# Dealing a chunk's rows in DRAM in steps of sixteen, in an NHWC group-convolution block on eight cores

## The chip, the cores and the metric

The program runs on all eight NeuronCores of one Trainium2 chip. Each core works on four of the 32 images, and no data passes between cores. The metric is device microseconds of the slowest core, as the median of several executions. A profile of one execution comes with it: for each core it holds the start and the duration of every instruction and of every DMA packet.

## The reference

The reference is one ShuffleNet-like block on `x` of shape (32, 56, 56, 512) in float32: a grouped 1x1 convolution from 512 to 128 channels, batch norm and ReLU, a channel shuffle, a depthwise 3x3 convolution, two batch norms, a grouped 1x1 convolution back to 512 channels, batch norm, the residual and a ReLU.

```python
h = group_conv1x1(x, w1, b1)                    # 8 groups, 64 -> 16 channels each
h = jax.nn.relu(bn(h, ...1))
h = channel_shuffle(h, G)
h = bn(depthwise3x3(h, dw_w, dw_b), ...2)
h = bn(h, ...3)
h = bn(group_conv1x1(h, w2, b2), ...4)          # 8 groups, 16 -> 64 channels each
return jax.nn.relu(x + h)
```

Input and output are 205.5 MB each for the chip, 25.7 MB each for a core.

## The kernel before, in words

**Chunks.** A core's four images are cut into 18 chunks of image rows: 14 full chunks of 14 rows (784 pixels) and four half chunks of 7 rows (two at the very start and two at the very end). Channels lie on the 128 partitions, four channel blocks (`KC = 4`) side by side, so a full chunk is 128 partitions x 3136 float32, 1568 KB, and 12,544 bytes of each partition. The host lays `x` out so that a chunk is one contiguous piece of DRAM, 128 rows, row p for partition p. The output is laid out likewise and put back in order on the host.

**Compute.** For every chunk TensorE makes the first convolution (L491, `conv1`, 32 output partitions per matmul), ScalarE applies batch norm and ReLU into `r_sb` (L345), ScalarE or VectorE writes the centre tap of the depthwise convolution (L355 or L428), and VectorE adds eight more taps (L440). TensorE makes the second convolution (L503, `conv2`) into PSUM that ScalarE has seeded with the residual (L365), and ScalarE applies the last ReLU from PSUM back into the chunk's own place in `x_sb` (L371). The output is stored from there. The order of TensorE's and ScalarE's work is the list `TURNS`.

**Transfers.** All DMAs are issued by SyncE (SP) on one queue, in this order: the constants (L267), loads of chunks 0 to 14 (`load`, L260), stores of chunks 0 to 3 (`store`, L265), loads of chunks 15 to 17, which wait until the chunks whose place they take have been stored (L259), and the stores of chunks 4 to 17. A store waits for ScalarE's last ReLU of its part (`out_ready`, L264). Chunks 0 to 8 are stored in one DMA each, chunks 9 to 16 in two halves of the columns, and the last chunk in four quarters. That is 18 loads, 29 stores and one DMA for constants. In the end SP waits for all stores (L281). The two sides of every load and store come from two helpers: `on_chip` names 128 partitions of `x_sb`, and `dram` (L214 to L217) names 128 rows of the chunk's piece of DRAM, and of each row the columns wanted.

Of the kernel before, what the change touches and what calls it, by code (L numbers as in the profile page):

```python
# [11 lines left out]
P = 128  # L12
IMAGES, H, W, C = 32, 56, 56, 512
# [32 lines left out]
PAIRS = 4  # L46
SEEDS_AHEAD = 2
STORES_FIRST = 4

LEADS = [3] * 6 + [4] * 2 + [5] * 2 + [6] * 5 + [4, 3, 3]  # L50
R_BEFORE = [0, 1]
# [18 lines left out]
def pixels(c):  # L70

    return (CHUNKS[c][2] - CHUNKS[c][1]) * W


def first_pixel(c):
    return CHUNKS[c][0] * H * W + CHUNKS[c][1] * W
# [80 lines left out]
def build(nc, x, consts, out):  # L157
    ctx = ExitStack()
    with ctx:
# [53 lines left out]

        def dram(buf, c, lo=0, hi=KC):  # L214

            whole = buf[first_pixel(c) * C:(first_pixel(c) + pixels(c)) * C].rearrange("(p f) -> p f", p=P)
            return whole[:, lo * pixels(c):hi * pixels(c)]  # L217

        def on_chip(c, lo=0, hi=KC):
            return x_sb[:, PLACE[c] + lo * pixels(c):PLACE[c] + hi * pixels(c)]  # L220
# [34 lines left out]
        @block.sync  # L255
        def _(sp):
            def load(c):
                for b in displaced(c):
                    sp.wait_ge(stored[b], 16 * len(store_parts(b)))  # L259
                sp.dma_start(on_chip(c), dram(x, c)).then_inc(loaded[c], 16)  # L260

            def store(c):
                for lo, hi in store_parts(c):
                    sp.wait_ge(out_ready, c * KC + hi)  # L264
                    sp.dma_start(dram(out, c, lo, hi), on_chip(c, lo, hi)).then_inc(stored[c], 16)  # L265

            sp.dma_start(const_sb[:, :], consts).then_inc(consts_in, 16)  # L267
            load(0)
            load(1)
            load(2)  # L270
            for c in range(3, RESIDENT - 1):
                load(c)
            sp.wait_ge(w2_ready, 1)
            load(RESIDENT - 1)
            for c in range(N_CHUNKS):
                store(c)
                if c == STORES_FIRST - 1:
                    for late in range(RESIDENT, N_CHUNKS):
                        load(late)
            for c in range(N_CHUNKS):  # L280
                sp.wait_ge(stored[c], 16 * len(store_parts(c)))  # L281
# [289 lines left out]
```

## Time and profile before

| | |
|---|---|
| median of 2 runs | 161.29 us (161.28 to 161.31) |
| the profiled execution, its own time | 160.2 us |
| its span on the slowest core, first to last instruction | 158.5 us (157.1 to 158.5 over the eight cores) |
| outside the span | 1.7 us |
| busy in the span: TensorE, VectorE, ScalarE, GpSimd | 81%, 80%, 80%, 5% |
| DMA packets of the SP queue | 6912, 51.50 MB |

How to read it: the eight cores do the same work on other images, and their spans lie within 1.4 us, so one core stands for all. The busy shares of three compute engines are nearly the same, so no engine's share alone says what ends the span. The profile also gives, for every stretch of time, the mean busy share of the core's sixteen DMA engines and the rate in GB/s that they moved together. The rows below are of core 5, one of the two cores with the longest span.

### The profile page before, as it was taken

Reading aid. Unit: us, or ns where it says so; the run is one execution under the profiler, and the core shown is the slowest. Engines: PE = TensorE matmul, PEld = TensorE weight load, DVE = VectorE, ACT = ScalarE, POOL = GpSimd, SP = SyncE. Lnnn points to the kernel's source line nnn. Section 1 sums busy time; section 2 is a strip of 40 time slices with the busy share of each in tenths; the row PEclk is TensorE's granted clock in tenths of the full one; section 3 lists DMA queues with packets and bytes.
Section 4 is the critical chain, followed back from the end, with each engine's and each line's share of the span. In section 5 each row is a group of like instructions: output and inputs, shape, how many; then the busy total and the mean of one; then the engine's idle time right before and its main releaser. Section 6 shows DMA issues by size and latency. Waiting matters only on the chain.

```text
span 158.5 us, 1639 instructions; the slowest of 8 cores (157.1 to 158.5 us)
## 1 busy us (share of the span) xinstructions
PE 128.9 (81%) x528; PEld 55.8 (35%) x528; DVE 126.1 (80%) x136; ACT 126.6 (80%) x172; POOL 7.8 (5%) x30
## 2 busy tenths in 40 slices
PE   6271987799889795799999959999999999989200
PEld 2010432335334251444453525544444434433000
DVE  0509789999999999999999999999999999800000
ACT  3033299989999999189999995999999999999300
POOL 4284000000000000000000000000000000000000
PEclk9999999999999999699999995999999999999855
DMA  4999999999999999999999999999999999999992
GB/s 86 230 336 348 333 320 339 337 364 317 344 350 329 352 318 352 352 348 434 364 206 231 354 244 386 413 348 355 348 344 342 338 359 350 353 355 350 360 347 89
DMA packets 6919, 51.59 MB, mean 326 GB/s; under 512 B 768, under 2 KB 1408, under 8 KB 4224
## 3 DMA queue, kind: packets, MB, share of 16 engines
q1 hardware_dynamic: 6912, 51.50, 96.8%
q8 instruction: 4, 0.07, 0.2%
q14 instruction: 3, 0.02, 0.0%
HBM read 25.81 MB, written 25.69 MB: 325 GB/s over the span
## 4 chain that ended last, share of the span: by engine, by line
DVE 38%; ACT 22%; issue 16%; DMA 9%; PE 8%; SPq 1%; DVEq 0%; ACTq 0%
DVE s_sb L440 36%; ACT ps L365 12%; DMA x_sb<-x 9%; ACT x_sb L371 8%; PE ps L503 6%; PE ps L491 2%; ACT r_sb L345 2%; DVE s_sb L428 1%; ACT s_sb L355 1%; SPq L260 1%; SPq L267 0%; DVEq L447 0%; ACTq L364 0%
## 5 line engine op out<-in xcount | busy, mean ns | idle before, releaser
L440 DVE SCALAR_TENSOR_TENSOR s_sb<-r_sb,const_sb,s_sb 128x770 f32<-128x770 f32 (+11 forms) x112 | 118.9, 1123 | 7.7 <-ACT s_sb L355 5.3
L503 PE MATMUL ps<-s_sb,w_sb 128*128 128x392 f32 x256 | 97.7, 524 | 8.4 <-DVE s_sb L440 4.5
L503 PEld LDWEIGHTS ps<-s_sb,w_sb 128*128 128x128 f32 x256 | 46.4, 195 | 60.2 <-ACT ps L365 18.6
L365 ACT ACTIVATE ps<-x_sb,work_sb 128x784 f32<-128x784 f32 (+1 forms) x72 | 65.3, 907 | 0.0
L371 ACT ACTIVATE x_sb<-ps 128x784 f32<-128x784 f32 (+1 forms) x72 | 56.9, 809 | 6.2 <-PE ps L503 6.2
L491 PE MATMUL ps<-x_sb,const_sb 128*32 128x392 f32 x256 | 27.5, 544 | 8.9 <-DMA x_sb<-x 8.9
L345 ACT ACTIVATE r_sb<-ps,work_sb 128x784 f32<-128x784 f32 (+1 forms) x18 | 17.2, 957 | 12.4 <-PE ps L491 12.4
L491 PEld LDWEIGHTS ps<-x_sb,const_sb 128*32 128x32 f32 x256 | 6.8, 114 | 26.7 <-issue 16.1
L355 ACT ACTIVATE s_sb<-r_sb,work_sb,const_sb 128x784 f32<-128x784 f32 (+2 forms) x7 | 8.0, 1138 | 0.2
L428 DVE TENSOR_SCALAR s_sb<-r_sb,const_sb,work_sb 128x784 f32<-128x784 f32 (+2 forms) x7 | 5.2, 741 | 0.0
L510 PE MATMUL ps<-s_sb 1*128 1x512 bf16 x8 | 3.6, 626 | 1.4 <-POOL s_sb L296 1.4
L401 DVE TENSOR_SCALAR sq_in<-const_sb 128x7 f32<-128x7 f32 x1 | 0.2, 170 | 3.7 <-DMA const_sb<-consts 3.7
L324 POOL TENSOR_SCALAR x_sb<-x_sb,work_sb 128x128 f32<-128x128 f32 x4 | 2.4, 619 | 0.1
L510 PEld LDWEIGHTS ps<-s_sb 1*128 1x128 bf16 x8 | 1.0, 136 | 3.0 <-issue 1.7
L481 PEld LDWEIGHTS ps<-x_sb 128*128 128x128 f32 x8 | 1.6, 300 | 1.3 <-issue 1.3
L332 ACT ACT_TABLE_LOAD x1 | 1.3, 1283 | 0.8 <-PEq L557 0.8
L481 PE MATMUL ps<-x_sb 128*128 128x128 f32 x8 | 1.8, 393 | 0.0
L332 ACT ACTIVATE sq_out<-sq_in 128x7 f32<-128x7 f32 x1 | 0.2, 207 | 1.8 <-DVE sq_in L401 1.8
L321 POOL COPY x_sb<-const_sb 64x16 f32<-64x16 f32 x8 | 1.6, 194 | 0.5
L336 ACT COPY w_sb<-ps 128x512 f32<-128x512 f32 x1 | 0.6, 575 | 0.0
L296 POOL MEMSET s_sb<- 1x512 bf16 x1 | 0.5, 514 | 0.3 <-POOLq L557 0.3
L327 POOL TENSOR_TENSOR work_sb<-work_sb,const_sb 128x4 f32<-128x4 f32 x1 | 0.5, 522 | 0.1
(28 smaller groups left out, 6.0 us busy)
## 6 DMA issues: line engine op xcount, KB each, us to landing
x_sb<-x SPq DMA_DIRECT2D x14, 1568.0 KB, 36.0
out<-x_sb SPq DMA_DIRECT2D x16, 784.0 KB, 19.1
out<-x_sb SPq DMA_DIRECT2D x7, 1568.0 KB, 27.6
x_sb<-x SPq DMA_DIRECT2D x4, 784.0 KB, 11.0
out<-x_sb SPq DMA_DIRECT2D x2, 392.0 KB, 10.2
out<-x_sb SPq DMA_DIRECT2D x4, 196.0 KB, 8.5
const_sb<-consts SPq DMA_DIRECT2D x1, 117.5 KB, 2.9
```

The lines of the kernel that those rows point to most:

```text
L321: nc.gpsimd.tensor_copy(dst[:, :, at:at + 2], w2_dense[half, k]).then_inc(tables, 1)
L324: nc.gpsimd.tensor_scalar(diagonal[:, k], ident, scale4[:, k:k + 1], None, ALU.mult)\
L345: nc.scalar.activation(by_bank(r_rows(image, lo, hi)), pair(t), ACT.Relu, bias=bias1, scale=scale1).then_inc(r_ready, 1)
L355: nc.scalar.activation(s_of_group(g), r_rows(*group_rows(g)), ACT.Identity, bias=beta, scale=tap_column(0, 0)).then_inc(centred_act, 1)
L365: nc.scalar.activation(pair(t), by_bank(on_chip(c, k, k + 1)), ACT.Identity, bias=bias4[:, k:k + 1]).then_inc(seeded, 1)
L371: nc.scalar.activation(by_bank(on_chip(c, k, k + 1)), pair(t), ACT.Relu).then_inc(out_ready, 1)
L428: nc.vector.tensor_scalar(s_of_group(g), r_rows(*group_rows(g)), tap_column(0, 0), beta, ALU.mult, ALU.add).then_inc(centred_dve, 1)
L440: nc.vector.scalar_tensor_tensor(dst, rows(r_rows(image, lo + dr, hi + dr), dc), tap_column(dr, dc), dst, ALU.mult, ALU.add).then_inc(done, 1)
L481: last = nc.tensor.matmul(ps[:, 2 * (t % PAIRS), k * P:(k + 1) * P], w2_wide[:, k * P:(k + 1) * P], diagonal[:, k], start=(k == 0), stop=T ...
L491: last = nc.tensor.matmul(bank(t, h)[2 * MID * k:2 * MID * (k + 1)], w1_sb[:, k], x_sb[:, at:at + HALF], start=True, stop=True)
L503: last = nc.tensor.matmul(bank(t, h), w2_sb[:, k * P:(k + 1) * P], s_of(c, h * HALF, (h + 1) * HALF), start=False, stop=True, skip_group_c ...
L510: nc.tensor.matmul(ps[:, b], zeros[0:1, 0:P], zeros[:, :], start=True, stop=True).then_inc(banks_open, 1)
```

## The change

The 128 rows of a chunk's piece of DRAM are dealt to the partitions in another order. Before, row p belonged to partition p. Now the piece is read as 8 groups (b) of 16 rows (a), and row 16 b + a belongs to partition 8 a + b: sixteen neighbouring rows in DRAM belong to sixteen different blocks of eight partitions. The host permutes input and output to match, outside the timed program. `dram` names the DRAM side with three dimensions (a, b, columns), the on-chip side stays 128 partitions. The length of a row, the bytes and the number of DMAs stay as they were; constants are loaded as before.

```diff
+SHARES = 16
...
-            whole = buf[first_pixel(c) * C:(first_pixel(c) + pixels(c)) * C].rearrange("(p f) -> p f", p=P)
-            return whole[:, lo * pixels(c):hi * pixels(c)]
+            whole = buf[first_pixel(c) * C:(first_pixel(c) + pixels(c)) * C].rearrange("(b a f) -> a b f", a=SHARES, b=P // SHARES)
+            return whole[:, :, lo * pixels(c):hi * pixels(c)]
...
-        chunks = [x_cores[core, first_pixel(c):first_pixel(c) + pixels(c)].transpose(2, 1, 0).reshape(-1)
+        chunks = [x_cores[core, first_pixel(c):first_pixel(c) + pixels(c)].transpose(2, 1, 0)
+                  .reshape(SHARES, P // SHARES, -1).transpose(1, 0, 2).reshape(-1)
...
+            part = part.reshape(P // SHARES, SHARES, -1).transpose(1, 0, 2)
```

No instruction moves on any engine. What changes is the shape that SP's DMAs carry. Here are SP's rows from the first loads to the stores of full chunks, of before (-) and of the change (+); each shows the side that is written, `x_sb` for a load and `out` for a store, as its dimensions.

```order
-L260 DMA x_sb<-x 128x1568 x2
-L260 DMA x_sb<-x 128x3136 x13
-L265 DMA out<-x_sb 128x1568 x2
-L265 DMA out<-x_sb 128x3136 x2
...
+L261 DMA x_sb<-x 128x1x1568 x2
+L261 DMA x_sb<-x 128x1x3136 x13
+L266 DMA out<-x_sb 16x8x1568 x2
+L266 DMA out<-x_sb 16x8x3136 x2
```

The order and the counts are the same. On the DRAM side the outermost dimension was 128 and is now 16, with 8 rows inside each; on the partition side it stays 128.

## Rows read from the trace of the kernel before

**Rows 1.** Busy time by stretch; the last columns: DMA engines' busy share, GB/s.

```profile
core 5: us, PE busy (x) PEld busy (x) DVE busy (x) ACT busy (x) POOL busy (x), PEclk, DMA share, GB/s
0.00:4.00 4.00, 2.64 (x7) 0.96 (x8) 0.23 (x2) 1.46 (x2) 1.87 (x10) 1.00 0.43 77
4.00:16.00 12.00, 4.09 (x23) 0.54 (x25) 6.96 (x24) 2.82 (x5) 5.94 (x21) 1.00 1.00 305
16.00:71.00 55.00, 47.48 (x262) 19.72 (x264) 52.37 (x48) 48.85 (x65) 0.00 (x0) 1.00 0.99 340
71.00:75.00 4.00, 4.00 (x19) 2.18 (x12) 4.00 (x3) 4.00 (x6) 0.00 (x0) 1.00 1.03 433
79.00:87.00 8.00, 7.47 (x34) 3.79 (x35) 7.86 (x6) 7.36 (x11) 0.00 (x0) 1.00 1.01 221
103.00:151.00 48.00, 45.17 (x145) 19.70 (x143) 34.70 (x44) 46.16 (x67) 0.00 (x0) 1.00 1.01 350
151.00:158.00 7.00, 0.00 (x0) 0.00 (x0) 0.00 (x0) 0.00 (x0) 0.00 (x0) 0.57 0.59 207
```

**Rows 2.** The DMA view: packets, the SP queue, and issues with median us to landing.

```profile
DMA packets 6919, 51.59 MB, mean 326 GB/s; under 512 B 768, under 2 KB 1408, under 8 KB 4224
q1 hardware_dynamic: 6912, 51.50, 96.6%
x_sb<-x SPq DMA_DIRECT2D x14, 1568.0 KB, 35.4
out<-x_sb SPq DMA_DIRECT2D x16, 784.0 KB, 17.7
out<-x_sb SPq DMA_DIRECT2D x7, 1568.0 KB, 28.2
out<-x_sb SPq DMA_DIRECT2D x4, 196.0 KB, 6.9
const_sb<-consts SPq DMA_DIRECT2D x1, 117.5 KB, 2.8
```

**Rows 3.** Waits of SP's queue: who was waited for, us in total, times, longest.

```profile
SPq L265 <- ACT x_sb L371: 79.7, 25, 9.2
SPq L259 <- DMA out<-x_sb: 23.7, 1, 23.7
```

**Rows 4.** The store line on SP: issue ns min/median/max, first and last start in us.

```profile
L265 SPq DMA_DIRECT2D out<-x_sb x29: 332/332/5275, 27.8 to 149.4; - x29
```

**Rows 5.** The chain that ended last, its start: start us, us, what.

```profile
1.23 0.42 SPq L260
...
2.17 13.72 DMA x_sb<-x
15.89 0.04 issue
15.93 2.89 PE ps L491 x16
```

**Rows 6.** The same chain, its last piece on an engine.

```profile
148.87 0.50 ACT x_sb L371
```

## The prediction

> **What bounds the kernel now.** I read the busy time by stretch first [rows 1]. After a start of 4 us the sixteen DMA engines are busy for the whole of the work: their share is 0.99 to 1.03 in every row from 4 to 151 us. What differs is the rate. It is 340 GB/s while loads run alone (16 to 71 us), 350 GB/s while stores run alone (103 to 151 us), 433 GB/s where the last loads and the first stores meet (71 to 75 us), and 221 GB/s from 79 to 87 us. So a busy DMA engine can move 433 / 16 = 27.1 GB/s, and it can also be busy all the time at half of that. Second, the DMA view [rows 2]: 51.59 MB at a mean of 326 GB/s are all of the 158.5 us, and the SP queue's packets take 96.6% of the sixteen engines' span. A store of 784 KB lands 17.7 us after its issue and a full one 28.2 us after, where the constants, alone on the queue, need 2.8 us: each transfer stands in a line of earlier ones. Third, SP's waits [rows 3]: it waits 79.7 us for ScalarE's output before it issues stores, but since a line of 17 us lies behind each issue, the engines don't run dry.
>
> Compute lies close behind. VectorE is busy 52.37 of 55 us from 16 to 71 us, ScalarE 46.16 of 48 us from 103 to 151 us [rows 1]. The chain of waits begins with 13.72 us for the first loads [rows 5] and has its last engine instruction end at 148.87 + 0.50 = 149.4 us [rows 6]; 9.1 us of the span lie behind it. So transfers and compute are nearly in balance: a faster queue gains only what is left before 16 us and behind 149.4 us, and a slower one shows in full.
>
> **The change part by part.** The host's permutation is outside the timed program. Compute instructions are untouched. Bytes, DMA counts and contiguous rows (12,544 bytes for a full chunk) are as before, so the 6912 packets of [rows 2] stay 6912.
>
> *Issue.* Each of 47 DMAs has one more dimension. Issuing costs 332 ns at the median [rows 4]. If it cost nothing more, the sum is unchanged; if it doubled, 47 x 0.33 = 15.5 us of SP's time would lie under the line of 17.7 us that stands behind it [rows 2], and only the first load and the last store would show it, 2 x 0.33 = 0.7 us. I take 0.
>
> *Order of addresses in DRAM.* Engines that move in step now work on neighbouring rows instead of distant ones. The rows don't show what that is worth. It lies between nothing and the best rate shown, 433 instead of 340 to 350 GB/s; I take nothing, since the two long stretches of loads alone and of stores alone are alike within 3% and look like a ceiling of their own. The other end is the first rival.
>
> *Which engine moves which partitions.* This is the term that I believe decides. The outermost dimension of the DRAM side falls from 128 to 16. A transfer that is cut into sixteen shares along it can now be cut in one way only: share a is one step of 16, which is partitions 8 a to 8 a + 7. With 128 on both sides, any sixteenth of the partitions could be a share. The 433 GB/s of [rows 1] show that in the old cut all sixteen engines could run at 27.1 GB/s at once, so none stood in another's way at the on-chip memory. For the new cut no row shows this. Price it as doors into on-chip memory of 27.1 GB/s each, one per engine in the old cut, where two of the new shares meet for half of their rows at one door and for the other half at another. Two engines of a pair that go in step then share one door while the other is idle: 433 / 2 = 217 GB/s, which is close to the 221 GB/s that the stretch 79 to 87 us shows for busy engines. If one is d rows ahead (0 to 4), four rows take 8 - d row times instead of 4. With d anywhere between 0 and 4 that is 6 on the mean, so 433 x 4 / 6 = 289 GB/s. Fair sharing leaves d as it is, so only chance moves it, and I take the mean. A transfer is done when its slowest share is: the pair that is last may average d = 1.8 rather than 2, which is 6.2 / 6 = 1.033 of the time (an estimate).
>
> The Trainium skill bears on this term in two places. "SBUF — State Buffer", section "Door 1: The DMA port swizzle", has DMA ports of 27.2 GB/s, each serving partitions 4 n to 4 n + 3 and the four that lie 32 above; by it, shares four blocks apart meet at the same two ports. "DMA: Bandwidth & Descriptors", section "The descriptor swizzle", states that a 128-partition transfer is dealt so that each engine writes one port only. By those figures the ceiling without meeting is 435 GB/s, which the 433 of the trace bears out, and the mean with meeting 290.
>
> *The sum,* on the profiled execution. The first 4 us move 77 x 4 = 0.31 MB and stay. The other 51.28 MB at 289 GB/s take 177.4 us, times 1.033 is 183.3 us. In the last row, 151 to 158 us, the engines are busy 0.59 and move 207 x 7 = 1.45 MB, which would take 5.0 us at 289: 2.0 us of running out stay. Together 4 + 183.3 + 2.0 = 189.3 us of span; 1.7 us lie outside, 191.0 us beside 160.2. The median before is 1.1 us above its profiled execution, so I forecast 192 us. Compute, at 149.4 us now, gets its loads later and stays behind the queue: TensorE's wait for loads at L491 is what grows first, then VectorE's for ScalarE's `r_sb`, and the 221 GB/s stretch is no longer an exception. The bounds of this case: 217 GB/s throughout gives 4 + 51.28 / 0.2165 + 2 = 242.9 us, 245 us with what lies outside; engines that meet a quarter as often as at random, d = 3.5 or 385 GB/s, leave nothing to see under the present ceiling.
>
> **The rivals.**
>
> *Faster: the DRAM order lifts the ceiling.* If neighbouring rows let loads run at 433 instead of 305 GB/s before 16 us [rows 1], the 11.9 us from 4 us to the end of the first wait [rows 5] carry 3.6 MB, which then take 8.4 us: 3.5 us saved. After that VectorE and ScalarE fill 95% of their stretches, and the rest of the gain in rate goes into waiting for them. At the end the line in front of the last stores is shorter: the 196 KB stores land in 6.9 us, the constants alone in 2.8 [rows 2], some 2 us of it to save. 160.2 - 5.5 = 154.7, 156 us against the median. It decides if loads alone run above 340 GB/s by more than the first wait needs. For it speaks that 433 is reached at all; against it that 340 and 350 hold steadily for 103 us.
>
> *No change: the ceiling is elsewhere, and the shares don't meet or don't change.* Then 340 and 350 GB/s stay, with 160.2 us profiled and 161.3 us median. For it speak the even rates of loads and stores, and that a meeting costs nothing as long as the meeting engines keep up 21 of their 27 GB/s. "HBM Reference", section "Specifications (TRN2)", of the Trainium skill gives 358 GB/s of memory for each core when two share it; the 340 to 350 of the trace lie 2 to 5% under it. The transfers could also be dealt as before whatever the dimensions say; then it is the same case.
>
> *Slower to the full extent: the pairs stay in step.* All engines start each transfer from one queue, and fair sharing does not part them. 245 us, as worked out. Against it speaks that chance delays of single packets part them, since a mean rate of 340 under a peak of 433 means that many packets take longer than the best.
>
> **How the numbers follow.** Shares that meet, anywhere from 170 to 242 us: 0.70, most likely 192 us. In step to the end: 0.05, 245 us. No change: 0.14, 161 us. Faster: 0.11, 156 us. The range is 158 to 242 us: it leaves out the faster case and the extreme one, 0.16 together, and has to reach to 158 because without the unchanged case it would hold only 0.70. The likeliest case's own range is 170 to 242 us. About 2% is what a measurement of this kernel can tell from no change. Slower by over 2% (above 164.5 us) is 0.75, within 2% 0.14, faster 0.11.
>
> **What the changed profile would show.** If I am right, the DMA engines stay busy at a share near 1, 6912 packets of 51.50 MB take more time each, and the two long stretches fall to between 250 and 310 GB/s, loads and stores alike; the issue line still reads near 332 ns; VectorE and ScalarE show new waits, led by TensorE's wait for loads at L491 and so at ScalarE's L345, and the span ends with the stores. If loads and stores keep 340 and 350 GB/s, the door term is nil. If the stores fall and the loads don't, or the reverse, the doors bind one direction only. If rates rise and VectorE's busy share in its stretch is unchanged, the faster rival holds. The forecast is wrong above all if two shares never meet at one place, or if the engines part so far that they seldom meet.

## The result, and the profile after

The changed kernel takes 198.16 us (median of 11 runs, 197.12 to 199.64) where the kernel before takes 160.91 us (median of 10 runs, 160.48 to 161.41): a ratio of 1.2315, with a 95% interval of 1.2283 to 1.2346. The forecast was 192 us, and slower. The total is near, but two terms of the sum were wrong, in opposite directions. The profile shows both. (All times are of executions in the faster of the two states that this program shows; one of the four executions of the first experiment fell in the slower state and is left out.)

First the busy time by stretch of the changed kernel, with the columns of [rows 1]; it is core 6, the slowest, and its span is 196.6 us.

```profile
core 6: us, PE busy (x) PEld busy (x) DVE busy (x) ACT busy (x) POOL busy (x), PEclk, DMA share, GB/s
4.00:16.00 12.00, 4.02 (x19) 0.47 (x17) 4.73 (x19) 2.40 (x4) 5.39 (x20) 1.00 1.02 229
16.00:71.00 55.00, 34.50 (x165) 13.35 (x166) 37.75 (x41) 30.92 (x44) 0.00 (x0) 0.91 1.01 217
71.00:104.00 33.00, 28.64 (x135) 12.52 (x134) 31.44 (x19) 26.40 (x33) 0.00 (x0) 0.90 1.01 221
104.00:112.00 8.00, 8.00 (x36) 3.79 (x35) 8.00 (x6) 8.00 (x11) 0.00 (x0) 1.00 0.99 334
112.00:136.00 24.00, 21.20 (x71) 9.69 (x70) 23.68 (x22) 21.84 (x29) 0.00 (x0) 1.00 1.01 251
136.00:190.00 54.00, 34.89 (x104) 14.68 (x102) 20.26 (x30) 35.83 (x54) 0.00 (x0) 0.85 1.01 356
190.00:197.00 7.00, 0.00 (x0) 0.00 (x0) 0.00 (x0) 0.00 (x0) 0.00 (x0) 0.50 0.57 207
```

The DMA engines are busy from 4 to 190 us, as before. Loads alone run at 217 to 221 GB/s from 16 to 104 us, where they ran at 340 until 71 us. That is half of the 433 GB/s of [rows 1]. Stores alone run at 356 GB/s, as fast as the 350 of before. So the loss is all in the loads. The fifteen loads that are issued first hold two half chunks and 13 full ones, 14 x 1.606 = 22.5 MB: 66 us at 340 GB/s and 103 us at 219, which is 37 us more (36.5 unrounded). The medians differ by 37.3 us.

The DMA view and two lines of SP's queue answer to [rows 2 to 4].

```profile
q1 hardware_dynamic: 6912, 51.50, 98.2%
x_sb<-x SPq DMA_DIRECT2D x14, 1568.0 KB, 54.6
out<-x_sb SPq DMA_DIRECT2D x16, 784.0 KB, 31.8
```

```profile
SPq L260 <- DMA out<-x_sb: 37.9, 1, 37.9
```

```profile
L266 SPq DMA_DIRECT2D out<-x_sb x29: 537/1777/14567, 37.0 to 179.3; - x29
```

Packets and bytes are the same. A full load lands 54.6 us after its issue instead of 35.4. Issuing a store takes at least 537 ns instead of 332 [rows 4], and 1777 ns at the median. The median rises with the slow loads and not with the form: old stores behind new loads show 332 and 1978 ns, new stores behind old loads 538 and 539 ns (the first two experiments). It costs nothing here: the DMA share is 0.99 to 1.02 from 4 to 190 us. The wait before the late loads (L260 now, L259 in [rows 3]) grows from 23.7 to 37.9 us.

Then the waits of the compute engines (us in total, times, longest), of before and then of the change, and the three longest pieces of the new chain of waits (start us, us, what).

```profile
ACT r_sb L345 <- PE ps L491: 12.9, 6, 5.6
PE ps L491 <- DMA x_sb<-x: 9.0, 4, 3.5
DVE s_sb L440 <- ACT s_sb L355: 4.9, 2, 4.5
```

```profile
ACT r_sb L346 <- PE ps L492: 40.1, 10, 7.8
PE ps L492 <- DMA x_sb<-x: 33.2, 9, 5.9
DVE s_sb L441 <- ACT s_sb L356: 19.6, 5, 9.1
DVE s_sb L441 <- ACT r_sb L346: 10.2, 5, 4.5
```

```profile
5.67 44.70 DMA x_sb<-x
...
75.00 37.91 another core or an unknown queue
...
113.00 18.38 DMA x_sb<-x
```

TensorE waits 33.2 us for loads where it waited 9.0, ScalarE 40.1 us for TensorE's first convolution, VectorE 29.8 us for ScalarE. The chain that had 13.72 us of loads in front [rows 5] now holds 44.70 us of them, and 18.38 us for the first of the late ones. The profile names no releaser for the 37.91 us between them; they are as long as SP's wait at L260, in which the late loads wait for the first stores to land, and those stand behind the loads on the queue.

### The profile page after: what moved, and what is told of

Its sections match the earlier page's. It is cut to its first block, busy times and chain, and to the rows that moved or that the text cites. A ratio compares the mean times of both kernels' runs of the same rounds, so it can differ in the third digit from the quotient of the medians.

```text
span 196.6 us, 1639 instructions; the slowest of 8 cores (192.0 to 196.6 us)
## 1 busy us (share of the span) xinstructions
PE 133.9 (68%) x528; PEld 55.5 (28%) x528; DVE 126.4 (64%) x136; ACT 126.9 (65%) x172; POOL 7.4 (4%) x30
## 3 DMA queue, kind: packets, MB, share of 16 engines
q1 hardware_dynamic: 6912, 51.50, 98.2%
## 4 chain that ended last, share of the span: by engine, by line
DMA 32%; another core or an unknown queue 21%; ACT 15%; PE 10%; issue 6%; SPq 3%; ACTq 0%
DMA x_sb<-x 32%; ACT ps L366 9%; PE ps L504 6%; ACT x_sb L372 5%; PE ps L492 4%; SPq L261 2%; ACT s_sb L356 0%; SPq L266 0%; ACT r_sb L346 0%; SPq L268 0%; ACTq L365 0%; ACTq L345 0%; SPq L260 0%
## 5 line engine op out<-in xcount | busy, mean ns | idle before, releaser
L492 PE MATMUL ps<-x_sb,const_sb 128*32 128x392 f32 x256 | 31.8, 619 | 33.4 <-DMA x_sb<-x 33.2
L346 ACT ACTIVATE r_sb<-ps,work_sb 128x784 f32<-128x784 f32 (+1 forms) x18 | 17.1, 952 | 40.1 <-PE ps L492 40.1
L492 PEld LDWEIGHTS ps<-x_sb,const_sb 128*32 128x32 f32 x256 | 7.3, 123 | 53.1 <-DMA x_sb<-x 37.0
L299 POOL MEMSET x_sb<- 128x512 f32 x1 | 0.5, 521 | 0.0
## 6 DMA issues: line engine op xcount, KB each, us to landing
x_sb<-x SPq DMA_DIRECT2D x14, 1568.0 KB, 54.6
out<-x_sb SPq DMA_DIRECT2D x2, 392.0 KB, 22.5
```

Source lines behind the costliest of these rows:

```text
L346: nc.scalar.activation(by_bank(r_rows(image, lo, hi)), pair(t), ACT.Relu, bias=bias1, scale=scale1).then_inc(r_ready, 1)
L492: last = nc.tensor.matmul(bank(t, h)[2 * MID * k:2 * MID * (k + 1)], w1_sb[:, k], x_sb[:, at:at + HALF], start=True, stop=True)
```

## The experiments

**One direction at a time.** The first pair of runs gives the new form to one direction alone.

```diff
# loads alone: stores name 128 rows again
-                    sp.dma_start(dram(out, c, lo, hi), on_chip(c, lo, hi)).then_inc(stored[c], 16)
+                    sp.dma_start(dram_old(out, c, lo, hi), on_chip(c, lo, hi)).then_inc(stored[c], 16)
...
# stores alone: loads name 128 rows again
-                sp.dma_start(on_chip(c), dram(x, c)).then_inc(loaded[c], 16)
+                sp.dma_start(on_chip(c), dram_old(x, c)).then_inc(loaded[c], 16)
```

> Only the loads take the new form; the stores name 128 rows as before. Theory (loads alone pay: two shares meet at one way into on-chip memory): loads alone stay near 218 GB/s, 198 us, within 2% of the changed kernel. Rival (both directions pay, and the stores' part is hidden in the changed kernel's stretches): under 190 us.

Measured: 198.82 us (median of three runs), ratio to before 1.2352 (1.2281 to 1.2422).

> Only the stores take the new form. Theory (loads alone pay): loads alone at 340 GB/s, stores alone at 350 GB/s, 161 us within 2%. The forecast's own term (289 GB/s in both directions): 25.7 MB of stores take 89 instead of 73 us, so about 177 us.

Measured: 160.63 us, ratio 1.0001 (0.9978 to 1.0023). The stretches of the run with new stores:

```profile
16.00:71.00 55.00, 48.32 (x248) 20.74 (x240) 52.66 (x48) 48.04 (x64) 0.00 (x0) 0.97 1.00 338
103.00:151.00 48.00, 43.18 (x139) 18.56 (x137) 34.06 (x44) 44.18 (x65) 0.00 (x0) 0.99 1.01 350
```

In this kernel loads carry the whole loss, and the new stores run at the old 350 GB/s. The forecast's term for stores falls.

**The cut or the order in DRAM.** The change does two things at once: it cuts the transfers into blocks of eight partitions, and it puts neighbouring rows of DRAM under the sixteen engines. The next two runs part them. The first cuts 16 x 8 but keeps the old order of the rows (a gap keeps the dimensions apart); the second deals the rows to 32 blocks of four.

```diff
# 16 x 8, old order, loads alone
+            size = pixels(c) * C + SHARES * GAP
+            at = first_pixel(c) * C + c * SHARES * GAP
+            return buf[at:at + size].rearrange("(a r) -> a r", a=SHARES)[:, 0:size // SHARES - GAP]\
+                .rearrange("a (b f) -> a b f", b=P // SHARES)
...
# 32 x 4
-SHARES = 16
+SHARES = 32
```

> Loads name 16 x 8 rows, but the rows lie in DRAM in the old order, with 512 bytes left free after every eight so that the two dimensions stay apart; stores as before. Theory (the cut into blocks of eight partitions): loads alone near 218 GB/s, 198 us. Rival (sixteen engines on neighbouring rows of DRAM slow each other): distant rows again, so 340 GB/s and 161 us.

Measured: 198.67 us, ratio 1.2361 (1.2323 to 1.2400), with loads alone at 216 GB/s:

```profile
16.00:71.00 55.00, 36.58 (x168) 14.42 (x168) 35.96 (x38) 31.44 (x43) 0.00 (x0) 0.88 1.01 216
```

> The same change with 32 in place of 16: rows in DRAM are dealt to 32 blocks of four partitions, for loads and stores, so neighbouring rows still belong to different blocks, but a share need not be eight partitions in a row. Theory (the cut): no two shares need meet, loads 340 GB/s, 161 us within 2%. Rival (neighbouring rows in DRAM): near 218 GB/s and 198 us. If the order in DRAM helps by itself, below 158 us.

Measured: 161.84 us, ratio 1.0063 (1.0042 to 1.0085). Its two stretches of loads and of stores alone:

```profile
16.00:71.00 55.00, 46.47 (x242) 19.69 (x243) 51.92 (x49) 46.05 (x62) 0.00 (x0) 0.97 1.00 339
103.00:151.00 48.00, 45.63 (x146) 19.77 (x144) 36.29 (x46) 46.63 (x68) 0.00 (x0) 1.00 1.01 352
```

The cut does it. Without neighbouring rows the loss is complete, and with neighbouring rows but another cut there is none. The order in DRAM gains nothing either: 339 against 340 GB/s for loads, and a time 0.6% longer. (Which partitions an engine takes is read off the dimensions here and below; no view names the engines.)

**Each cut by itself.** Ten transfers ahead of the kernel before, each alone on the queue; the program waits for each to land before it issues the next. `rows(x, c, a, b)` names a shares of b rows in chunk c's piece of DRAM, dealt as in the change.

```diff
+            alone(1, sp.dma_start(on_chip(13)[0:32], rows(x, 13, 4, 8)))
+            alone(2, sp.dma_start(on_chip(12)[0:32], rows(x, 12, 8, 4)))
+            alone(3, sp.dma_start(on_chip(11)[0:64], rows(x, 11, 8, 8)))
...
+            alone(9, sp.dma_start(rows(out, 9, 16, 8), on_chip(9)))
+            alone(10, sp.dma_start(dram(out, 8), on_chip(8)))
```

> The kernel before, with ten transfers ahead of it, each alone on the queue (the next is issued when it has landed), rows of 12.5 KB. At 27.1 GB/s a row takes 0.46 us, and about 2 us pass at the ends. Loads: 4 shares of 8 rows on 32 partitions; 8 shares of 4 rows on the same 32 partitions; 8 shares of 8 rows on 64 partitions; 16 shares of 4 rows on 64 partitions; 16 shares of 8 rows (the change); the old 128 rows. Theory (shares that meet at a door halve, others don't): 5.7, 3.9, 9.4, 5.7, 9.4 and 5.7 us. Rival (a share of eight neighbouring partitions is slow by itself, met or not): 9.4 us for the first too. Rival (the number of engines at work counts): the first three alike per row. Stores: 4 x 8, 8 x 8, 16 x 8 and old: theory 5.7, 9.4, 9.4 and 5.7 us.

SP's timeline on core 4 (start us, us, engine, line). From one start to the next is the time of one transfer, from issue to landing. L276 to L281 are the six loads in the order of the expectation, L282 to L285 the four stores.

```profile
0.80 0.85 SPq L276 DMA_DIRECT2D x_sb<-x  x1
7.74 0.71 SPq L277 DMA_DIRECT2D x_sb<-x  x1
13.03 0.62 SPq L278 DMA_DIRECT2D x_sb<-x  x1
24.19 0.60 SPq L279 DMA_DIRECT2D x_sb<-x  x1
30.48 0.56 SPq L280 DMA_DIRECT2D x_sb<-x  x1
41.33 0.36 SPq L281 DMA_DIRECT2D x_sb<-x  x1
48.10 0.71 SPq L282 DMA_DIRECT2D out<-x_sb  x1
54.06 0.66 SPq L283 DMA_DIRECT2D out<-x_sb  x1
63.07 0.58 SPq L284 DMA_DIRECT2D out<-x_sb  x1
72.07 0.35 SPq L285 DMA_DIRECT2D out<-x_sb  x1
77.71 0.35 SPq L286 DMA_DIRECT2D const_sb<-consts  x1
```

Loads: 6.94, 5.29, 11.16, 6.29, 10.85 and 6.77 us. Four shares of eight rows take hardly longer than the old 128 rows (6.94 against 6.77), so a block of eight partitions is not slow by itself. Eight such shares take 11.16 us and sixteen 10.85: the loss needs shares that lie four blocks, 32 partitions, apart. The old cut moves the same 128 rows as the last and loses nothing. The eight cores agree: eight shares take 9.56 to 11.16 us, four take 6.00 to 6.97. The stores show it as well: 5.96 us for four shares, 9.01 and 9.00 for eight and sixteen, 5.64 for the old cut. So doors bind in both directions when a transfer begins in step. (The whole kernel took 235.44 us with these transfers in front, and 220.29 us with those of the last run below; neither says anything about the change.) The fixed part of about 2 us was too small for loads, where it is some 3. The rule of the Trainium skill that the prediction named ("SBUF — State Buffer", "Door 1: The DMA port swizzle": four partitions and the four that lie 32 above share a port) fits all ten within 0.7 us, by an estimate of 0.46 us a row and 3.1 us at the ends of a load, 2 us at those of a store.

**Are stores spared, or out of step?** Stores in step pay in that run, and stores in the kernel do not. Two runs make the store of each chunk begin in step: from chunk 5 on, SP waits until the chunk before it has been stored. One has new stores, one old.

```diff
+                if c > STORES_FIRST:
+                    sp.wait_ge(stored[c - 1], 16 * len(store_parts(c - 1)))
```

> Stores alone take the new form, and from chunk 5 on a store is issued only when the chunk before it has been stored, so that all sixteen engines begin each store in step. Theory (going out of on-chip memory the doors don't bind): a full store of 1568 KB lands as fast as in the same kernel with old stores, about 1.6 MB / 433 = 3.7 us and some 2 us more. Rival (stores share doors too and were only out of step): 1.6 MB / 217 = 7.4 us and some 2 us more, about 9.4 us.

> The kernel before with the same wait between stores, as the measure for the run with new stores: a full store of 1568 KB lands in about 6 us; the whole is longer than 161 us, since SP waits for each landing. Theory: the two runs agree within 2%; rival (shared doors for stores): the new stores land 3.7 us later each.

Measured in one run each: 205.69 us with new stores, 179.27 us with old ones. Issues to landing, new and then old:

```profile
out<-x_sb SPq DMA_DIRECT2D x16, 784.0 KB, 6.9
out<-x_sb SPq DMA_DIRECT2D x7, 1568.0 KB, 9.3
```

```profile
out<-x_sb SPq DMA_DIRECT2D x16, 784.0 KB, 5.3
out<-x_sb SPq DMA_DIRECT2D x7, 1568.0 KB, 6.5
```

My theory for this pair fell and its rival held: a full store lands in 9.3 instead of 6.5 us. Stores share doors too. In the kernel they run free, one behind the other, and then lose nothing (350 GB/s in the run with new stores). How they then get past each other is not shown; the last run below gives a part of it.

**Can loads be parted?** If loads are slow only because they stay in step, holding back one engine of each pair should free them. Two runs tried it on the changed kernel, and a third, the control, holds back both engines of a pair alike.

```diff
# parted pairs, then the control
+            for k, c in zip((12, 4), (13, 12)):
...
+            for k, c in zip((8, 8), (13, 12)):
...
+                sp.dma_start(on_chip(c)[0:k], spare(c)[0:k]).then_inc(delayed, 16)
...
# parted by copies from DRAM to DRAM
+                sp.dma_start(first_of(out, c)[0:k], first_of(x, c)[0:k]).then_inc(delayed, 16)
```

> The changed kernel with two small extra loads behind the load of chunk 1: 12 rows, which occupy engines 0 to 11, then 4 rows, which occupy engines 0 to 3 (12.5 KB a row, into places that are loaded over later). Engines 0 to 3 fall behind 4 to 7, and 8 to 11 behind 12 to 15, each by about the time of four rows. Theory (shares four blocks apart meet at one door, and stay in step because nothing parts them): parted, they meet seldom; loads alone rise from 218 to between 289 and 340 GB/s and the time falls to 163 to 178 us. Rival (a fixed lower rate of this cut, whoever is in step): 218 GB/s stay, 199 us or more.

Measured: 198.86 us, ratio 1.2256 (1.2163 to 1.2348); the kernel before took 162.81 us beside this run and the next.

> The control to the run with parted pairs: two extra loads of 8 rows each, which both occupy engines 0 to 7, so that the lower eight engines fall behind the upper eight but shares four blocks apart stay in step. Theory (pairs four apart): loads alone stay near 218 GB/s, 198 to 203 us. Rival (any disturbance parts what is in step, or other engines are the pairs): loads rise as in the run with parted pairs, under 185 us.

Measured: 201.16 us, ratio 1.2389 (1.2299 to 1.2478).

> As the run with parted pairs, but the two small transfers behind the load of chunk 1 copy DRAM to DRAM (50 KB on each of engines 0 to 11, then 50 KB on each of 0 to 3), so that they cross no way into on-chip memory and the other engines go on at their own pace meanwhile. Theory (pairs four apart, in step): loads alone between 289 and 340 GB/s, 163 to 178 us. Rival (the engines hold each other to one pace, whatever their offsets): 219 GB/s and 7.3 us for a full chunk as in the changed kernel, 198 to 201 us.

Measured: 200.66 us in one run. The stretch of loads from 30 to 100 us of the three, in this order, ends in the same rate:

```profile
30.00:100.00 70.00, 54.73 (x247) 21.87 (x248) 55.53 (x45) 48.45 (x64) 0.00 (x0) 0.85 1.01 220
```

```profile
30.00:100.00 70.00, 53.28 (x246) 21.52 (x247) 56.93 (x47) 48.56 (x64) 0.00 (x0) 0.88 1.01 220
```

```profile
30.00:100.00 70.00, 53.75 (x246) 22.18 (x247) 56.94 (x46) 48.48 (x64) 0.00 (x0) 0.88 1.01 220
```

Parting the pairs frees nothing: 220 GB/s with each. That the pairs were apart follows from how the rows were given out; no view shows single engines. The trace keeps the sixteen landings of each load, without an engine's name. From 30 to 100 us the first and the last of them lie 0.8 to 3.5 us apart in the changed kernel, depending on the core, and 1.5 to 4.3 us in these three runs. So the engines did not go exactly in step in the changed kernel either. The theory that loads are slow because of their step falls for loads that follow each other, and with it the formula that made 289 of an offset. The control says nothing more, since there was no gain for it to lack.

**An offset by itself.** The last run measures an offset of four rows on eight shares alone, for loads and for stores.

```diff
+            sp.dma_start(on_chip(11)[0:64], rows(x, 11, 8, 8)).then_inc(probes, 16)
+            alone(1)
+            sp.dma_start(on_chip(13)[64:80], rows(x, 13, 4, 4)).then_inc(probes, 16)
+            sp.dma_start(on_chip(12)[0:64], rows(x, 12, 8, 8)).then_inc(probes, 16)
+            alone(3)
+            sp.dma_start(on_chip(10)[64:96], rows(x, 10, 8, 4)).then_inc(probes, 16)
+            sp.dma_start(on_chip(9)[0:64], rows(x, 9, 8, 8)).then_inc(probes, 16)
+            alone(5)
...
```

> The kernel before, with six measures ahead of it, first loads, then stores: 8 shares of 8 rows on partitions 0 to 63 alone (shares four apart meet, in step); the same with 4 shares of 4 rows on partitions 64 to 79 queued ahead, which hold back engines 0 to 3 by four row times (1.9 us at 27.1 GB/s) and nobody else; the same with 8 shares of 4 rows on partitions 64 to 95 ahead, which hold back all eight alike. Theory (two shares take turns at the doors once they are four rows apart): loads 10, then 10 - 1.9 = 8, then 12 us; stores 9, 7 and 11 us. Rival for loads (engines hold each other to one pace, so an offset saves nothing): 10, 11 to 12, and 12 us.

SP's timeline on core 2; a measure lasts from its first start to the first start of the next.

```profile
0.80 0.81 SPq L275 DMA_DIRECT2D x_sb<-x  x1
10.57 0.70 SPq L277 DMA_DIRECT2D x_sb<-x  x1
...
22.26 0.68 SPq L280 DMA_DIRECT2D x_sb<-x  x1
...
34.64 0.66 SPq L283 DMA_DIRECT2D out<-x_sb  x1
43.62 0.68 SPq L285 DMA_DIRECT2D out<-x_sb  x1
...
51.92 0.68 SPq L288 DMA_DIRECT2D out<-x_sb  x1
...
62.16 0.36 SPq L291 DMA_DIRECT2D const_sb<-consts  x1
```

Stores: 8.98 us in step, 8.30 with one engine of each pair held back, 10.24 with both held back. On this core the offset is faster than no offset, though it moves more bytes; on cores 1, 3, 5 and 7 the two are level (8.58 and 8.57 us on core 3). So stores do take turns, though they save 1.7 to 1.9 of the 4 us that perfect turns were expected to save. Loads: 9.77, 11.69 and 12.38 us, so the offset saves 0.7 us on this core. The cores disagree on loads. The saving is 0.5 us on cores 0 and 3, and 1.5 to 1.9 us on cores 4, 6 and 7, about as much as for stores. The loads of core 6:

```profile
0.80 0.81 SPq L275 DMA_DIRECT2D x_sb<-x  x1
10.51 0.70 SPq L277 DMA_DIRECT2D x_sb<-x  x1
...
20.83 0.68 SPq L280 DMA_DIRECT2D x_sb<-x  x1
...
33.04 0.66 SPq L283 DMA_DIRECT2D out<-x_sb  x1
```

There 10.32 us with one of each pair held back stand against 12.21 with both. So a load alone can take turns in part, and this run, made once, doesn't decide between theory and rival for loads. The rival rests on the kernel runs, where loads follow each other. What keeps those at the slow pace is not settled. An order or a buffer on the way into on-chip memory that one busy door fills for all is a guess; no run here looks inside.

## Why the prediction was right or wrong, point by point

- **What bounds the kernel: right.** The DMA engines stay busy, the 6912 packets are the same, and the loss reaches the end in full. The waits that were named grew in the order that was named: TensorE for loads at the first convolution, ScalarE for it, VectorE behind ScalarE.
- **Issue at nothing: right in the sum, wrong in what the profile would show.** The line does not read near 332 ns; its least value is 537 ns. Twenty-nine stores at 0.2 us more each make 6 us of SP's time, under a queue that does not run dry. New stores alone pay it too and leave the time as it was (ratio 1.0001).
- **The order in DRAM at nothing: right.** The deal by 32, a like order without the cut, shows it: 339 GB/s for loads and a ratio of 1.0063.
- **The cut into blocks of eight: that shares meet was right, what the meeting costs was wrong twice.** Loads of shares 32 partitions apart that begin in step take about twice as long, less the 3.1 us at the ends (11.16 against 6.94 us with them). The step that failed is "fair sharing leaves d as it is, so only chance moves it, and I take the mean", with 289 GB/s for everything. In the kernel, loads got none of the relief that an offset was to bring: 217 to 221 GB/s, the value that the prediction had for engines in step, which it had given 0.05 as a case of the whole kernel. Stores, running free, got all that the old ceiling allows: 356 GB/s.
- **The errors cancelled, by luck.** An estimate: with 25.8 MB of loads at 219 instead of 289 GB/s the sum grows by 28.5 us; with 25.7 MB of stores at 350 it falls by 15.5 us, and the 5.9 us for the last pair fall out. 192 + 28.5 - 15.5 - 5.9 = 199 us, against 198.16 measured. So the near total is luck and no proof of the 289: a kernel that only loads would have taken a third longer than forecast in its transfers (289 / 219 = 1.32), and one that only stores would have lost nothing.
- **What was to be seen.** "Loads and stores alike" between 250 and 310 GB/s is what the profile refuted. The text held ready that "the doors bind one direction only"; the drained stores show that this too is not quite so, since stores in step pay 9.3 instead of 6.5 us.
- **The rivals.** Faster by the order in DRAM and no change are both out. Full extent holds for loads, and its ground (that engines stay in step) is not what the runs show: loads stay as slow with the pairs held apart.

## What to carry to other kernels

When a transfer's outermost dimension is changed, ask first which partitions each sixteenth of it now takes, before asking about addresses: 16 x 8 cost 23% here, and 32 x 4 with the same kind of order in DRAM cost 0.6%. Price loads and stores apart, each by a row for its own direction, and measure a disputed cut alone on the queue. A total that comes out near does not show that its terms did.

## What the runs showed of the hardware that was not expected

While no stores run beside them, loads of the 16 x 8 cut move at 216 to 221 GB/s in every run of the kernel that has them, with or without small transfers meant to part the engines, while stores of the same cut run at 350 to 356 GB/s once they follow each other freely, and at 9.3 us for 1568 KB when each begins in step. With one engine of each pair held back, loads in the kernel gained nothing: 220 GB/s in two runs, as in the control. A load alone saved 0.5 to 1.9 us by the same offset, depending on the core. "DMA: Bandwidth & Descriptors" of the Trainium skill, section "Back-pressure in remote DMA", states for transfers between cores that a full destination port holds up the engines that share the way to it; these loads come from DRAM, and no run here shows which way they share.

The stretch at about half rate where the first stores end and the late loads begin, 221 GB/s in [rows 1], is there in the kernel with 32 blocks too (224 GB/s from 79 to 87 us), which loses nothing by its cut. So it does not come from the 16 x 8 cut, it does not support the 217 GB/s beside which the prediction set it, and its cause was not tried.
